# More fill matmuls in the last tile's chain, and the affinity's parts turned earlier into another bank

**Profiler page.** The page is one execution under the profiler, slowest core; times in us unless marked ns, Lnnn a source line. Parts: engine busy times, 40 slices in busy tenths (PEclk is TensorE's granted clock), DMA queues, the critical chain, the costliest instruction groups (busy, mean ns, idle before and its releaser), DMA issues. The chain is left out here.

```text
span 114.0 us, 3982 instructions; the slowest of 8 cores (109.8 to 114.0 us)
## 1 busy us (share of the span) xinstructions
PE 100.5 (88%) x1600; PEld 81.8 (72%) x1600; DVE 77.0 (68%) x267; ACT 53.4 (47%) x122; POOL 35.6 (31%) x90
## 2 busy tenths in 40 slices
PE   0389799999999999999997656999999999999980
PEld 0348588877867667687883415989899899999960
DVE  4945589977978689832234898038497887988331
ACT  4541753466345527879785254523233432434410
POOL 6140279143052240562350464000303214034110
PEclk9999999999999999999999996555999999999999
DMA  2973000004403332049643000401230412000001
GB/s 41 216 198 145 0 6 0 3 6 115 121 0 73 96 100 87 3 119 174 177 124 115 0 0 0 121 0 17 101 103 17 115 22 99 0 6 0 6 3 46
DMA packets 3762, 7.34 MB, mean 64 GB/s; under 512 B 544, under 2 KB 1056, under 8 KB 3744
## 3 DMA queue, kind: packets, MB, share of 16 engines
q1 hardware_dynamic: 3600, 7.07, 23.6%
q10 hardware_dynamic: 144, 0.01, 0.1%
HBM read 6.95 MB, written 0.13 MB: 62 GB/s over the span
## 5 line engine op out<-in xcount | busy, mean ns | idle before, releaser
L1178 DVE TENSOR_REDUCE maxima<-bank 128x1 f32<-128x384 f32 (+3 forms) x44 | 25.4, 635 | 5.8 <-PE bank L715 5.8
L527 ACT ACTIVATE probs<-bank 128x512 f32<-128x512 f32 (+1 forms) x44 | 21.3, 563 | 11.5 <-PE bank L729 11.5
L400 POOL TENSOR_SCALAR_AFFINE_SELECT probs<-probs 128x512 f32<-128x512 f32 x15 | 9.3, 634 | 19.8 <-ACT probs L527 19.3
L711 PE MATMUL bank<-k_sets,q_pairs 32*128 32x256 f32 (+3 forms) x128 | 13.9, 461 | 0.9 <-DVE q_pairs L1149 0.8
L729 PE MATMUL bank<-q_pairs,k_sets 32*128 32x128 f32 x320 | 13.1, 285 | 0.1
L729 PEld LDWEIGHTS bank<-q_pairs,k_sets 32*128 32x128 f32 x320 | 11.0, 186 | 1.1 <-issue 0.8
L1326 DVE SCALAR_TENSOR_TENSOR beats<-bank,affinity,later 128x512 bf16<-128x512 f32 (+3 forms) x24 | 11.7, 544 | 0.0
L478 POOL CAST y_parts<-y 128x64 bf16<-128x64 f32 x7 | 1.7, 236 | 29.7 <-DVE y L1377 29.7
L788 PE MATMUL bank<-probs,v_sb 128*32 128x128 f32 x320 | 10.8, 276 | 0.0
L635 ACT ACTIVATE x_exp<-bank,modulate 128x128 f32<-128x128 f32 x8 | 3.7, 458 | 14.8 <-PE bank L988 14.8
L1018 PE MATMUL bank<-x_exp,weights 128*128 128x128 f32 x64 | 10.2, 307 | 0.0
(11 more groups left out here) (152 smaller groups left out, 172.6 us busy)
## 6 DMA issues: line engine op xcount, KB each, us to landing
weights<-in_expert_w SPq DMA_DIRECT2D x16, 320.0 KB, 3.0
rope_sb<-in_rope SPq DMA_DIRECT2D x2, 256.0 KB, 6.6
x_sb<-in_x SPq DMA_DIRECT2D x1, 256.0 KB, 3.2
attn_sb<-in_attn_w SPq DMA_DIRECT2D x1, 256.0 KB, 4.3
wmod_sb<-in_wmod SPq DMA_DIRECT2D x1, 256.0 KB, 6.8
wmod_sb<-in_wmod SPq DMA_DIRECT2D x1, 128.0 KB, 3.2
attn_sb<-in_attn_w SPq DMA_DIRECT2D x1, 128.0 KB, 6.6
out_x<-result SPq DMA_DIRECT2D x1, 128.0 KB, 1.7
```

Source lines behind the costliest of these rows:

```text
L400: last = pool.affine_select(out=w, in_=w, compare_op=ALU.is_ge, fill=0.0, base=0, pattern=[[0, RT], [1, 128]], channel_multiplier=-1)
L527: act.activation(probs[:, u % 4, i, 0:width(u)], bank[:, bank_of("exp", u, i), 0:width(u)], ACT.Exp, scale=SCALE).then_inc(free[bank_of("e ...
L711: last = pe.matmul(at[:, n, :], q_pairs[rt, j // 2, t * 128:(t + 1) * 128], k_sets[rt, j, 0:128 * (t + 1)], start=(n == 0), stop=False)
L1178: dve.tensor_reduce(to, scores, AX.X, ALU.max).then_inc(free[bank_of("max", u, i)], 1)
```

**Timings so far.**

- median of 3 runs: 115.83 us (115.51 to 116.51)
- profiled execution: 115.79 us
- its span, slowest core (core 3): 114.0 us
- spans of the eight cores: 109.8 to 114.0 us
- busy share, PE / DVE / ACT / POOL: 88% / 68% / 47% / 31%
- granted TensorE clock by fortieths of the span: full, but for four slices from about 69 to 80 us (6, 5, 5, 5 tenths)

**Computes.**

```python
# x: (4, 512, 128), 16 heads of 8, 8 experts of 512, each takes 128 tokens of a sequence
h = layernorm(x) * (1 + ca) + sa
x = x + ga * attention(h)                       # rope, causal, softmax
h = layernorm(x) * (1 + cb) + sb
affinity = softmax(h @ gate_w.T).transpose      # (4, 8, 512)
gating, idx = top_k(affinity, 128)              # the best tokens of each expert
x_in = h[idx]
hid = silu(x_in @ w_gate) * (x_in @ w_up)
out = zeros.at[idx].add(gating * (hid @ w_down))
x = x + gb * out
```

**Change tried.** Ten fill matmuls more are issued at six places of the chain. The parts of the affinity are transposed right behind the first count, into bank 6 in place of bank 4, without the wait for the second expert's beats; ScalarE copies them before it takes the first gathered tokens, and the first use of bank 6 by the gather waits for that copy.

```diff
+            act.wait_ge(parts_turned, 1)
+            act.copy(aff_rows[:, :], bank[0:E * PARTS, 6, 0:S // 2].bitcast(BF16)).then_inc(aff_rows_ready, 1)
             take_gathered(0)
-            act.wait_ge(parts_turned, 1)
-            act.copy(aff_rows[:, :], bank[0:E * PARTS, 4, 0:S // 2].bitcast(BF16)).then_inc(aff_rows_ready, 1)
...
             finish("heads", 2)
+            keep_warm(3)
+            finish("normed", 2)
             keep_warm(2)
-            finish("normed", 2)
-            keep_warm(1)
             finish("project", 2)
             spread_early(0)
             spread_early(1)
+            keep_warm(2)
             finish("centred", 2)
-            keep_warm(1)
+            keep_warm(2)
             finish("route", 2)
             turn_halves()
-            keep_warm(3)
+            keep_warm(7)
...
             def turn_parts():
                 pe.wait_ge(apart, 4)
-                pe.wait_ge(beats_ready, 2)
                 for t in range(T):
-                    last = pe.transpose(bank[0:E * PARTS, 4, t * 64:(t + 1) * 64].bitcast(BF16),
+                    last = pe.transpose(bank[0:E * PARTS, 6, t * 64:(t + 1) * 64].bitcast(BF16),
                                         aff_parts[:, t, :, :].rearrange("p e n -> p (e n)"), ident_b[:, :])
...
             # gather(e)
                 if e:
                     pe.wait_ge(onehot_t_ready, e)
+                else:
+                    pe.wait_ge(aff_rows_ready, 1)
...
-                if e == 0:
-                    pe.wait_ge(apart, 4)
...
-                if e == 0:
-                    turn_parts()
...
             # up(e)
-                if e == 0:
-                    pe.wait_ge(aff_rows_ready, 1)
...
-            warm_up(2, 3)
+            warm_up(3, 3)
             count(0)
+            turn_parts()
             gather(0)
```

**Outcome.** Faster: a run takes 3.1% less time than it did.

The kernel with the change takes 112.39 us (median of 4 runs, 112.15 to 112.50) against 115.88 us (115.51 to 116.51). The ratio is 0.969, with a 95% interval of 0.965 to 0.972: faster by 3.5 us. The profiled execution took 112.15 us, with a slowest span of 110.3 us where it was 114.0 us.

The account below looks back on a forecast made before the run. TensorE was taken to bound the kernel, its clock being what fills can touch. Slowest core 114.0 - 4.2 (low clock) - 0.3 (moved transposes) = 109.5 us, plus 1.8 us gives 111.3; predicted 111.4 us, between 110.8 and 113.5 us.

Parts of the forecast that it names:

- two terms of the sum: Savings taken off the slowest core's 114.0 us: 4.2 us for the low clock, 0.3 us for the moved transposes.
- TensorE's clock, held by the fills: Last tile's chain: fills in TensorE's short gaps keep all cores near 1.0 instead of falling to half the clock.
- the fills cost nothing: Last tile's chain: all fills land where TensorE waited, so the chain itself isn't stretched.
- The forecast of 3.0 us of work between 66 and 70 us: TensorE's work there grows from 1.6 to about 3.0 of 4 us, above the 2.8 that held full clock earlier.
- The price of the low clock: Spans of 109.8 us at clock 0.997 and 114.0 at 0.954: the low stretch costs the slowest core 4.2 us.
- The moved transposes: Between first gather and first gate: they leave the path, saving 0.53 us at low clock, 0.3 us at full.
- The 1.8 us between span and timed run: Added to the slowest core's forecast span of 109.5 us, giving 111.3 us for the timed run.
- The feared way to the other side: The 0.8 us gap ahead of the first gather still drops one core's clock; with late fills holding the chain, 115.8 us.

**Why the prediction was right, and where it was off.**

It forecast 111.4 us in a range of 110.8 to 113.5 us and faster; 112.39 us was measured, 3.5 us below the 115.88 us of before. The direction and the cause were right; two terms of the sum were mis-sized, and they account for 0.6 of the 1.0 us by which it was too low.

**The main cause: TensorE's clock, held by the fills.** In the kernel before, TensorE waited in short gaps of the last tile's chain, and then most cores ran the first experts' dense work at half the clock. In 16 executions, 128 cores come in four kinds: 24 at a mean granted clock of 0.997 or more (spans 110.0 us on average), 24 near 0.982 (111.6 us), 35 near 0.969 (112.1 us) and 45 near 0.954 (113.9 us); a 17th, of 119.52 us, had two cores at 0.905. Each of the 16 had at least one core near 0.954, and the slowest core is the time. With the ten fills alone the kernel took 112.34 us, ratio 0.970 (0.967 to 0.972); with the whole change no core of 64 fell, and their spans average 110.1 us, beside the 110.0 us of the cores that kept the clock before. With the moved transposes alone it took 116.08 us, ratio 1.001 (0.995 to 1.007), with 32 of 40 cores low.

In the profiled executions the granted clock is 0.50 or 1.00. On core 3 of the kernel before it fell at 69.4 us, after 2 us (66 to 68) in which TensorE worked 0.78 us. The same program dropped six cores at six different moments between 67.6 and 71.4 us, and two not at all. The Trainium skill states in "TensorE: Matmul & The Clock Gate", part 1, that a gate lets through half or all of the clock's pulses, by how busy TensorE has been recently. The traces agree in the two levels, and in that more work ahead kept the clock up. It states there too that how many matmuls run slow at a kernel's start differs from run to run of the same kernel. Here the falls in the middle of the kernel differ so.

**That the fills cost nothing: right.** From the last tile's first transposes to the first gather it takes 9.42 to 9.44 us on every core of the profiled executions, before and after, with the fills alone and with the move alone. All fills end before the result that TensorE waits for. The forecast of 3.0 us of work between 66 and 70 us was met with 3.00 us, up from 1.59 us.

**The price of the low clock: mis-sized, 4.2 us forecast.** The step took the slowest core's span less the fastest one's, 114.0 - 109.8 us, as the cost of the clock. But the two differed before the clock fell: at the attention's second group, near 53 us, the slowest core was already 53.63 - 53.22 = 0.41 us behind. That leaves 3.8 us for the clock. And the slowest of eight cores at the full clock isn't the fastest one: after the change the spans go from 109.7 to 110.3 us, with a like scatter at 53 us (53.35 to 53.79). The step should have kept the slowest core's own delay.

**The moved transposes: 0.3 us forecast, 0.14 us measured.** At the full clock, 1.61 us between the starts of gather and gate became 1.47 or 1.48 us on four cores after the change, but 1.55 to 1.58 us on the other four, where the gather itself took 0.92 or 0.93 us in place of 0.83 us; why, no run here shows. The step took the scaled tokens to be ready just behind. But where TensorE had idled 0.16 us and then spent 0.32 us on the transposes, it now idles 0.34 us ahead of the gate for ScalarE's scaling of the gathered tokens (0.46 us): 0.16 + 0.32 - 0.34 = 0.14 us. At half the clock 0.53 us was forecast, and 2.41 us between gather and gate became 2.07 us. Side by side, the fills alone and the whole change lie 0.17 us apart.

With the two terms as measured the sum is 114.0 - 3.8 - 0.14 = 110.1 us, beside 110.3 us measured. The slowest cores after the change, 6 and 7, explain the rest: near 53 us they stood 0.16 and 0.10 us further behind than the slowest core of before, and of the 0.14 us they gained 0.05 at most. The 1.8 us between span and timed run held (112.15 - 110.3 = 1.85 us); the median of four is another 0.24 us above that profiled execution.

**The feared way to the other side: not met.** It was that the gap of 0.8 us ahead of the first gather would drop a core by itself. Of it 0.50 us stays after the change, and no core of 64 fell. With the fills alone all 0.83 us of it stays, and 2 cores of 72 fell; such an execution took 114.24 or 114.46 us. So that price was about 2 us, and whether the moved transposes keep off those rare falls stays open.

**Which fills: not split in the prediction.** Four more fills in the gap of 1.23 us alone, which they cut to 0.37 us, gave 114.34 us beside 116.07 us, ratio 0.985 (0.978 to 0.993): the longest falls were gone, shorter ones were left on 12 of 32 cores. The other six alone gave 115.72 us beside 116.07 us: 25 of 48 cores fell, among them at least one near 0.954 in each execution. The gain needs both.

**What to carry to other kernels.**

Where TensorE waits in many short gaps ahead of a dense stretch, look at the granted clock of every core and of several executions, not of one: here the fall came at another moment on each core, other cores fell in each execution, and the slowest core decides. Matmuls that nobody reads cost the chain nothing here, as each group ended before the result that TensorE waits for. Fill the longest gap first (four fills there gave 1.7 us, six in the others 0.35 us), but expect the time to move fully only when no core falls any more. And take the cost of a disturbance from a core's own timeline, not from the difference to the fastest core.

**What the runs showed of the hardware.**

The low stretches came in few lengths. In the kernel before, cores 1 and 3 stayed at half the clock for about 10.2 us, cores 4, 5 and 7 for about 6.8 us and core 0 for 3.4 us. Their mean clocks were 0.954, 0.968 or 0.969, and 0.982. The falls went on although TensorE was busy: core 3 worked without a break from 70 to 80 us, and its clock came back only near 79.6 us. Why these lengths, no run here shows. From the shortest to the longest, the falls cost 1.6, 2.2 and 3.9 us on average against cores that never fell. Where a fall lies counts beside its length. Core 7's, from 67.6 us on, lay partly in the chain's gaps and cost 112.0 - 109.8 - 0.5 = 1.7 us, the 0.5 us being its delay against core 2 at 53 us. Core 4's was as long, but began at 71.4 us in the dense stretch; with no such delay it cost 112.6 - 109.8 = 2.8 us.
